# A graph layer on one core: the lower tiles of A by a crossbar transfer instead of TensorE

## Chip, cores and metric

The kernel runs on one core of a Trainium2 chip. The metric is the device time of one execution, in microseconds (us). The kernel before takes 1323.56 us, the median of three runs (1323.56 to 1324.42).

## What is computed

For each of 8 batches of 1024 nodes with 512 features, in float32:

```python
h = relu(layernorm(x))
z_l = h @ W_lang.T;  z_g = h @ W_grav.T;  v = h @ W_V.T
zn  = z_l / max(norm(z_l), EPS)
A_l = max(zn @ zn.T, 0) * not_eye
d2  = max(sq + sq.T - 2 * z_g @ z_g.T, 0)          # sq: row sums of z_g * z_g
A_g = exp(-d2 / (2 * sigma * sigma)) * not_eye
K_l = (A_l * adj) / max(rowsum(A_l * adj), EPS)     # and K_g likewise
K   = w_l * K_l + (1 - w_l) * K_g                   # w_l = sigmoid(gate_logit)
out = x + (K @ v) @ W_O.T
```

A_l and A_g are symmetric, 1024 x 1024. The adjacency adj is not symmetric, and is the same for all batches.

## The kernel before

A matrix of 1024 x 1024 is cut in 8 row tiles (0 to 7) of 128 rows, each in 8 tiles of 128 x 128. L and G name the two matrices A_l and A_g. Each factor of a product is held as a high and a low half in float16, and a product is three passes over them. Weights are prepared once in the head, where W_V and W_O are multiplied together, so that a batch has only z (16 pieces: 2 matrices x 4 x 2), v (8 pieces), the Gram matrices and K times v.

A batch on TensorE runs so: four diagonal pieces; eight v pieces; among these the transpose of a small column block (L998) and four "row" pieces, which spread the norms over all partitions (L1018); twenty off-diagonal pieces of the upper triangle of both matrices (L903). VectorE finishes each upper tile into `tri` (L809), and ScalarE puts exp on the G rows (L625). Then come steps s = 0 to 8. In step s TensorE computes z pieces 2s and 2s+1 of the next batch, brings the lower tiles of row s+2 by transposing the upper tiles of its column in `tri` with an identity (`raws`, L890), for L and for G, and computes product s-1, K's row s-1 times v (L1047). For that product the bank must have been emptied by VectorE: `aggregate` waits for `out_ready` of the row before (L1040).

VectorE in step s of a batch that isn't the last: low half of row s of K (`low_row`, L771), low half of z 2s, mask L of row s+2 (the transposed part from PSUM, L747, the rest from `tri`, L752), low half of z 2s+1, mask G of the same row, four small instructions to the scale `wr` (L758 to L761), the combination of L and G (`combine`, L766), which waits for ScalarE's scaling (L616), and the output s-1 (L876). ScalarE in step s: high half of row s (L612), high halves of two z pieces (L497), scaling of row s+2. The halves of a K row are transposed by crossbar transfers that SP issues (`transposes`, L399); SP also loads x and stores the output. POOL (GpSimd) computes the layernorm scales (`layernorm`, L453 to L460) and one power a batch (L482).

Seven batches run in a loop on each engine (`Fori`), the last one as straight code with other constants (`last`). The order of the pieces stands in `order()`, and where masks, scalings and the first row's halves stand among the off pieces is in `MASK_AT`, `SCALE_AT`, `COMBINE_AT` and `SPLIT0_AT`. The adjacency is loaded whole once (4 MB in `adjm`), and POOL clears its diagonal blocks (L477).

## Time and profile before

| | |
|---|---|
| median of the runs | 1323.56 us |
| time of the profiled execution | 1323.19 us |
| its span, first to last instruction | 1321.4 us |
| TensorE busy | 1292.1 us, 98% |
| VectorE busy | 802.6 us, 61% |
| ScalarE busy | 431.7 us, 33% |
| GpSimd busy | 113.7 us, 9% |
| granted clock of TensorE | 1.00 |
| transfers of the dynamic queue | 106.99 MB, 35.5% of 16 engines |

One row of the table is one engine's busy time as a share of the span. An engine with a small share may still be the one that others wait for in one stage. In the timelines "busy" of a matmul includes the pipeline, so what a matmul takes from TensorE is the distance between two starts. One batch in the loop takes about 160 us.

### The profile page before, as it was taken

How to read it: one execution, taken by the hardware profiler on the slowest of the kernel's cores; microseconds unless marked ns; L12 is line 12 of the kernel's file. 1: busy time of each engine (PE TensorE's matmuls, PEld its weight loads, DVE VectorE, ACT ScalarE, POOL GpSimd, SP SyncE). 2: the span in 40 equal slices, each digit the busy share in tenths (PEclk: the TensorE clock that was granted, in tenths of full speed). 3: DMA queues.
4: the chain of work that ended last, by engine and by line, in shares of the span. 5: the costliest groups of instructions: out<-in, count | busy, mean ns of one | idle time of the engine just before them, and what ended most of it. 6: DMA issues, size and time to landing. Idle time of an engine off the chain costs nothing.

```text
span 1321.4 us, 22384 instructions
## 1 busy us (share of the span) xinstructions
PE 1292.1 (98%) x7995; PEld 708.6 (54%) x7995; DVE 802.6 (61%) x2134; ACT 431.7 (33%) x703; POOL 113.7 (9%) x353
## 2 busy tenths in 40 slices
PE   7999999999999999999999999999999999999998
PEld 4465554655545555555556465564554555546553
DVE  5457774477635676366862677536775367743685
ACT  4334332343214332153321533215332243322231
POOL 4212000210002000030000300003000120000000
PEclk9999999999999999999999999999999999999999
DMA  8014144332534134441444413435044251441037
GB/s 331 4 38 92 33 96 104 89 65 49 105 88 105 40 65 96 101 102 25 87 85 118 89 24 80 96 98 96 17 99 93 82 96 32 96 96 33 17 64 160
DMA packets 225445, 108.58 MB, mean 82 GB/s; under 512 B 197680, under 2 KB 197680, under 8 KB 225328
## 3 DMA queue, kind: packets, MB, share of 16 engines
q1 hardware_dynamic: 225328, 106.99, 35.5%
q8 instruction: 77, 1.26, 0.4%
q14 instruction: 40, 0.33, 0.1%
HBM read 41.94 MB, written 16.78 MB: 44 GB/s over the span
## 4 chain that ended last, share of the span: by engine, by line
issue 71%; PE 18%; POOL 7%; DVE 2%; ACT 1%; POOLq 1%; DMA 0%; DVEq 0%; ACTq 0%
PE bank L903 12%; PE bank L1047 4%; POOL ln L455 2%; POOL ln L457 1%; POOL ln L460 1%; POOL nrm L482 1%; PE bank L890 1%; POOL ln L453 1%; POOL ln L458 1%; PE bank L949 1%; ACT mask_l L616 1%; DMA tri<-in_L_gnn_W_O_dram 0%; POOL spread L471 0%; DVE mask_l L747 0%; DVE mask_g L747 0%
## 5 line engine op out<-in xcount | busy, mean ns | idle before, releaser
L903 PE MATMUL bank<-zT 128*128 128x128 f16 (+3 forms) x3456 | 382.2, 272 | 5.4 <-issue 5.3
L903 PE MATMUL bank<-hT,W 128*128 128x512 f16 x1536 | 349.1, 379 | 0.0
L903 PEld LDWEIGHTS bank<-zT 128*128 128x128 f16 x3456 | 258.6, 98 | 128.6 <-issue 8.5
L1047 PE MATMUL bank<-v,KT 128*128 128x512 f16 x1152 | 256.1, 379 | 0.0
L903 PEld LDWEIGHTS bank<-hT,W 128*128 128x128 f16 x1536 | 150.0, 98 | 168.5 <-issue 0.6
L1047 PEld LDWEIGHTS bank<-v,KT 128*128 128x128 f16 x1152 | 112.7, 98 | 128.9 <-issue 0.2
L903 PE MATMUL bank<-W,hT 128*128 128x512 f16 x768 | 173.4, 379 | 0.0
L497 ACT ACTIVATE zT<-bank 128x512 f16<-128x512 f32 x128 | 75.2, 593 | 293.2 <-PE bank L903 293.2
L648 DVE TENSOR_TENSOR zT<-bank,zT 128x512 f16<-128x512 f32 x128 | 88.2, 689 | 121.9 <-ACT zT L497 121.7
L809 DVE SCALAR_TENSOR_TENSOR tri<-bank,col,rows 128x512 f32<-128x512 f32 (+3 forms) x160 | 93.5, 588 | 68.4 <-PE bank L903 67.0
L616 ACT ACTIVATE mask_l<-mask_l,wr 128x1024 f32<-128x1024 f32 x64 | 73.5, 1148 | 170.2 <-DVE wr L761 170.2
L903 PEld LDWEIGHTS bank<-W,hT 128*128 128x128 f16 x768 | 73.0, 98 | 79.6
L766 DVE SCALAR_TENSOR_TENSOR mask_l<-mask_g,wr,mask_l 128x1024 f32<-128x1024 f32 x64 | 82.1, 1283 | 52.2 <-ACT mask_l L616 51.5
L625 ACT ACTIVATE tri<-tri,beta 128x1024 f32<-128x1024 f32 (+3 forms) x64 | 49.6, 775 | 178.8 <-DVE tri L809 178.7
L876 DVE SCALAR_TENSOR_TENSOR xr<-bank,vun,xr 128x512 f32<-128x512 f32 x64 | 47.9, 748 | 94.6 <-PE bank L1047 85.5
L482 POOL TENSOR_TENSOR nrm<-sq,half_pos 128x8 f32<-128x8 f32 x8 | 13.2, 1647 | 938.3 <-DVE mask_l L781 938.3
L1047 PE MATMUL bank<-v,rows 128*128 128x512 f16 x384 | 85.5, 379 | 1.1 <-DVE xr L876 1.1
L890 PE MATMUL bank<-ident,tri 128*128 128x128 f32 x496 | 73.0, 278 | 8.5 <-DMA tri<-in_L_gnn_W_O_dram 6.5
L648 DVE TENSOR_TENSOR v<-bank,v 128x512 f16<-128x512 f32 x64 | 44.2, 691 | 57.8 <-ACT v L497 56.9
L890 PEld LDWEIGHTS bank<-ident,tri 128*128 128x128 f32 x496 | 61.8, 143 | 28.4 <-issue 6.7
L502 ACT ACTIVATE KT<-KT,ln 128x512 f32<-128x512 f32 x56 | 45.2, 807 | 53.7 <-POOL ln L460 53.7
L1047 PEld LDWEIGHTS bank<-v,rows 128*128 128x128 f16 x384 | 37.5, 98 | 44.9 <-DVE xr L876 1.6
(102 smaller groups left out, 908.2 us busy)
## 6 DMA issues: line engine op xcount, KB each, us to landing
xr<-in_x_dram SPq DMA_DIRECT2D x64, 256.0 KB, 2.8
out_dram<-xr SPq DMA_DIRECT2D x64, 256.0 KB, 2.2
KT<-in_x_dram SPq DMA_DIRECT2D x56, 256.0 KB, 3.7
...
```

Of the source, the lines that this page charges most:

```text
L455: k = step(nc.gpsimd.tensor_tensor(s[:, 0:1], s[:, 0:1], half_neg[:, :], ALU.pow))
L497: nc.scalar.activation(split_target(kind, k, HI), split_source(kind, where), ACT.Copy).then_inc(hi_ready[kind], 1)
L502: nc.scalar.activation(t, t, ACT.Relu, bias=ln[:, i, 3:4], scale=ln[:, i, 1:2]).then_inc(h_ready, 1)
L616: nc.scalar.activation(masked(L, i), masked(L, i), ACT.Copy, scale=wr[:, i % 2, L:L + 1]).then_inc(lscaled, 1)
L625: nc.scalar.activation(t, t, ACT.Exp, scale=beta[:, 0:1]).then_inc(exp_ready, 1)
L648: nc.vector.tensor_tensor(split_target(kind, k, LO), split_source(kind, where), split_target(kind, k, HI), ALU.subtract).then_inc(lo_ready ...
L766: nc.vector.scalar_tensor_tensor(masked(L, i), masked(G, i), wr[:, i % 2, G:G + 1], masked(L, i), ALU.mult, ALU.add).then_inc(k_ready, 1)
L809: return nc.vector.scalar_tensor_tensor(tri_at(m, i, j, n), src, col[:, m, i:i + 1], rows[:, m, j * P:(j + n) * P], op, op)
L876: nc.vector.scalar_tensor_tensor(xr[:, i % 2, :], product_bank(i, last)[:, :], vun[:, 0:1], xr[:, i % 2, :], ALU.mult, ALU.add).then_inc(o ...
L890: return nc.tensor.transpose(dst, src, ident[:, :])
L903: last = nc.tensor.matmul(dst, lhs(pl), rhs(pr), start=at == 0, stop=at == n - 1)
L1047: last = nc.tensor.matmul(product_bank(i, last_batch)[:, :], KT_of[i % KN][:, pl, j, :], v[:, pr, j, :], start=at == 0, stop=at == T * len ...
```

## The change

Seven batches get the lower tiles of A in another way. POOL takes tile column i of `tri` apart: the two 16-bit halves of each float32 element go into two planes (`split_planes`). SP sends each matrix's planes through the crossbar in one transfer (`transpose_planes`), and ScalarE puts the halves together again in the row's mask buffer (`merge_planes`). VectorE masks in place there, from SBUF, and TensorE's transposes remain in the last batch only. To make room, the adjacency is no longer kept whole: two buffers hold one row tile each, loaded again in each batch, with the diagonal cleared by POOL each time. `tri` is laid out so that the column tiles of the first four rows stand at an even distance. The column transpose and the row pieces come later among the v pieces. All loops are unrolled.

```diff
@@ -53,7 +54,11 @@
     HALF = N // BANK
     HB = BANK // P
     ZT = 2 * KC * HALF
-    ROW_AT = [sum(T - r for r in range(i)) for i in range(T + 1)]
+    TILES = T * (T + 1) // 2
+    def tile_at(i, j):
+        return T * i + j if i < T // 2 else T * T - (T + 1) * i + j
...
@@ -85,7 +90,8 @@
     V_LATE = 4
-    H_BEHIND, ROW_BEHIND = 2, 3
+    H_BEHIND, COLT_AT = 2, 4
+    ROWS_AT = {5: (0, 1), 6: (2,), 7: (3,)}
@@ -99,8 +105,7 @@
                 if k >= H_BEHIND:
                     seq.append(("h", k - H_BEHIND))
-                if 0 <= k - ROW_BEHIND < RW:
-                    seq.append(("row", k - ROW_BEHIND))
+                seq += [("row", r) for r in ROWS_AT.get(k, ())]
...
@@ -126,11 +131,13 @@
     RAW1_AT = 8
     MASK_AT = {5: (0, L), 7: (0, G), 9: (1, L), 11: (1, G)}
+    MERGE_AT = {6: (L, 1), 8: (G, 1), 14: (L, 2), 16: (G, 2)}
     SCALE_AT = {8: 0, 12: 1}
     COMBINE_AT = {13: 0}
     SPLIT0_AT = {True: 14, False: 17}
     PM = 4
+    AB = 2
     KT_DMA = 2 * 16
...
@@ -153,11 +160,13 @@
         ident16 = sb("ident16", [P, P], BF16)
         spread = sb("spread", [P, 2 * T, P], BF16)
         W = [sb(f"W{i}", [P, 2, KC, D], F16) for i in range(3)]
-        adjm = sb("adjm", [P, T, N])
+        adjm = sb("adjm", [P, AB, N])
         hT = sb("hT", [P, 2, KC, N], F16)
         zT = [sb(f"zT{m}", [P, 2, KC, N], F16) for m in (L, G)]
         v = sb("v", [P, 2, T, D], F16)
-        tri = sb("tri", [P, 2, ROW_AT[T] * P])
+        tri = sb("tri", [P, 2, TILES * P])
+        plane = sb("plane", [P, 2, 2 * (T - 1) * P], U16)
+        planeT = sb("planeT", [P, 2, 2 * (T - 1) * P], U16)
         mask_l = sb("mask_l", [P, 3, N])
         mask_g = sb("mask_g", [P, 2, N])
...
             return KT_DMA * nth(len(range(i % KN, T, KN)), b, i // KN)
+        def adj_turn(b, i):
+            return (b * T + i) % AB, (b * T + i) // AB + 1
+        def planes_of(buffer, m, i):
+            return buffer[:, m, 0:2 * i * P].rearrange("p (w j n) -> p w j n", w=2, j=i)
+        def halves(ap):
+            return ap.rearrange("p j (n w) -> p w j n", w=2)
+        def column(m, i):
+            t = tri[:, m, :].bitcast(U16).rearrange("p (t f) -> p t f", t=TILES)
+            n = min(i, T // 2)
+            groups = [(0, n, halves(t[:, i:i + T * (n - 1) + 1:T, :]))]
+            for j in range(T // 2, i):
+                groups.append((j, 1, halves(t[:, tile_at(j, i):tile_at(j, i) + 1, :])))
+            return groups
         def batch_of(kind, b):
...
@@ -377,7 +410,15 @@
             load_w(1)
             sp.dma_start(gs[:, 0:1], bass.AP(gate_logit.tensor, 0, [[0, P], [1, 1]])).then_inc(gs_loaded, 16)
             sp.dma_start(gs[:, 1:2], bass.AP(log_sigma.tensor, 0, [[0, P], [1, 1]])).then_inc(gs_loaded, 16)
-            sp.dma_start(adjm[:, :, :], adj.rearrange("(t p) m -> p t m", p=P)).then_inc(adj_loaded, 16)
+            def load_adj(b, i):
+                n, turn = adj_turn(b, i)
+                if turn > 1:
+                    sp.wait_ge(wr_ready, b * T + i - AB + 1)
+                sp.dma_start(adjm[:, n, :], adj[i % T * P:(i % T + 1) * P, :]).then_inc(adj_loaded[n], 16)
+            for i in range(AB):
+                load_adj(0, i)
             for i in range(2):
                 load_xr(0, i)
...
+                def transpose_planes(m, i):
+                    if i > 1:
+                        sp.wait_ge(merged[m], nth(T - 1, b, i - 2))
+                    sp.wait_ge(planes_ready[m], nth(T - 1, b, i - 1))
+                    sp.sem_inc(plane_begun, 1)
+                    sp.dma_start_transpose(planeT[:, m, 0:2 * i * P].rearrange("p (c n) -> p c n", n=P),
+                                           plane[:, m, 0:2 * i * P]).then_inc(plane_landed[m], 16)
+                for i in range(AB, 2 * AB):
+                    if not last:
+                        for m in (L, G):
+                            transpose_planes(m, i - 1)
+                    load_adj(b, i)
                 lag = KN if last else 2
                 for s in range(T + lag):
                     if s >= lag:
                         store(b, s - lag)
+                    if last:
+                        for i in {2: (4, 5), 3: (6,), 4: (7,)}.get(s, ()):
+                            load_adj(b, i)
                     if s < T:
                         transposes(s)
+                    if not last and s + 3 < T:
+                        for m in (L, G):
+                            transpose_planes(m, s + 3)
                     if s >= lag:
                         next_xr(s - lag)
-            with sp.Fori(0, B - 1) as b:
+                    if not last and s + 2 * AB < T + AB:
+                        load_adj(b, s + 2 * AB)
+            for b in range(B - 1):
                 batch(b, False)
             batch(B - 1, True)
...
                                         base=-2 * T * q, pattern=[[-1, 2 * T], [0, P]],
                                         channel_multiplier=1).then_inc(spread_step, 1)
-            pool.wait_ge(adj_loaded, 16)
-            for i in range(T):
-                d = adjm[:, i, i * P:(i + 1) * P]
+            def clear_diagonal(b, i):
+                n, turn = adj_turn(b, i)
+                pool.wait_ge(adj_loaded[n], 16 * turn)
+                d = adjm[:, n, i % T * P:(i % T + 1) * P]
                 nc.gpsimd.affine_select(out=d, in_=d, compare_op=ALU.not_equal, fill=0.0, base=0,
-                                        pattern=[[-1, P]], channel_multiplier=1).then_inc(adj_ready, 1)
+                                        pattern=[[-1, P]], channel_multiplier=1).then_inc(adj_ready[n], 1)
+            for i in range(AB):
+                clear_diagonal(0, i)
+            def split_planes(b, m, i):
+                if i > 1:
+                    pool.wait_ge(plane_landed[m], 16 * nth(T - 1, b, i - 2))
+                if m == L:
+                    pool.wait_ge(off_done, nth(OFF, b, off_piece(L, i - 1, i)))
+                else:
+                    pool.wait_ge(exp_ready, nth(T, b, i - 1))
+                for j, n, words in column(m, i):
+                    ins = nc.gpsimd.tensor_copy(planes_of(plane, m, i)[:, :, j:j + n, :], words)
+                ins.then_inc(planes_ready[m], 1)
             def batch(b, last):
                 pool.wait_ge(sq_ready, nth(1, b, 0))
@@ -484,8 +564,13 @@
                     steps[0] = 0
                     for i in range(T):
                         layernorm(b + 1, i)
-            with pool.Fori(0, B - 1) as b:
+                for i in range(AB, T if last else T + AB):
+                    if not last and i <= T:
+                        for m in (L, G):
+                            split_planes(b, m, i - 1)
+                    clear_diagonal(b, i)
+            for b in range(B - 1):
                 batch(b, False)
             batch(B - 1, True)
...
@@ -580,6 +665,8 @@
                             make_h(b + 1, k + 1, xl[:, (k + 1) % XL, :])
                     if kind == "off" and ends_row(k):
                         exp_row(b, off_pieces[k][1])
+                    if kind == "off" and k in MERGE_AT and not last:
+                        merge_planes(b, *MERGE_AT[k])
                     if kind == "off" and k in SCALE_AT:
                         scale_language(b, SCALE_AT[k])
                     if kind == "off" and k == SPLIT0_AT[last]:
@@ -600,6 +687,9 @@
                             high("z", b + 1, k, where["z", k][0])
                     if s + ahead < T:
                         scale_language(b, s + ahead)
+                    if s + 3 < T and not last:
+                        for m in (L, G):
+                            merge_planes(b, m, s + 3)
             def high_row(b, last, i):
                 act.wait_ge(k_ready, nth(T, b, i))
...
                 nc.scalar.activation(kn_of[i % 2][:, HI, :], masked(L, i), ACT.Copy).then_inc(k_hi, 1)
+            def merge_planes(b, m, i):
+                act.wait_ge(plane_landed[m], 16 * nth(T - 1, b, i - 1))
+                if m == L and i > 2:
+                    act.wait_ge(k_split, nth(T, b, i - 3))
+                if m == G and i > 1:
+                    act.wait_ge(k_ready, nth(T, b, i - 2))
+                nc.scalar.activation(halves(masked(m, i)[:, 0:i * P].bitcast(U16).rearrange("p (j f) -> p j f", j=i)),
+                                     planes_of(planeT, m, i), ACT.Copy).then_inc(merged[m], 1)
             def scale_language(b, i):
...
@@ -625,7 +725,7 @@
                 nc.scalar.activation(t, t, ACT.Exp, scale=beta[:, 0:1]).then_inc(exp_ready, 1)
             act.wait_ge(scal_ready, 1)
-            with act.Fori(0, B - 1) as b:
+            for b in range(B - 1):
                 batch(b, False)
             batch(B - 1, True)
...
@@ -730,8 +830,6 @@
             for k in range(KC):
                 low_weights(2, k, wvo[:, k, :])
             link(nc.vector.tensor_scalar_mul(vun[:, :], wun[:, 2:3], 1.0 / K_SCALE))
-            dve.wait_ge(adj_ready, T)
             link(nc.vector.memset(part[:, :, :, :], 0.0))
...
@@ -739,18 +837,26 @@
                 if m == L and i > 2:
                     dve.wait_ge(k_split, nth(T, b, i - 3))
+                turn = adj_turn(b, i)
+                if m == L:
+                    dve.wait_ge(adj_ready[turn[0]], turn[1])
+                row = adjm[:, turn[0], :]
                 scalar, op = ((0.0, ALU.max), (1.0, ALU.min))[m]
+                if i > 0 and not last:
+                    dve.wait_ge(merged[m], nth(T - 1, b, i - 1))
+                    nc.vector.scalar_tensor_tensor(masked(m, i)[:, 0:i * P], masked(m, i)[:, 0:i * P], scalar,
+                                                   row[:, 0:i * P], op, ALU.mult, accum_out=part[:, i, m, 0:1])
                 for piece, (pm, pi, j, n) in enumerate(raw_pieces):
-                    if (pm, pi) == (m, i):
-                        dve.wait_ge(raw_full, nth(RAW, b, piece))
+                    if (pm, pi) == (m, i) and last:
+                        dve.wait_ge(raw_full, piece + 1)
                         nc.vector.scalar_tensor_tensor(masked(m, i)[:, j * P:(j + n) * P], raw_at(piece, last)[0][:, 0:n * P], scalar,
-                                                       adjm[:, i, j * P:(j + n) * P], op, ALU.mult,
+                                                       row[:, j * P:(j + n) * P], op, ALU.mult,
                                                        accum_out=part[:, i, m, j // HB:j // HB + 1]).then_inc(raw_masked, 1)
                 if m == G:
                     dve.wait_ge(exp_ready, nth(T, b, i))
                 ins = nc.vector.scalar_tensor_tensor(masked(m, i)[:, i * P:N], tri_at(m, i, i, T - i), scalar,
-                                                     adjm[:, i, i * P:N], op, ALU.mult, accum_out=part[:, i, m, 2:3])
+                                                     row[:, i * P:N], op, ALU.mult, accum_out=part[:, i, m, 2:3])
                 if m == G:
...
@@ -1021,7 +1127,7 @@
                     if kind == "off":
                         m, i, j, n = off_pieces[k]
                         gram(m, i, j, n, bank_[:, 0:n * P]).then_inc(full["off"], 1)
-                        if k == RAW1_AT:
+                        if k == RAW1_AT and last_batch:
                             raws(L, 1)
                             raws(G, 1)
...
                         z_next(2 * s)
-                        if s + ahead < T:
+                        if s + ahead < T and last_batch:
                             raws(L, s + ahead)
                     for k in z_behind(s):
                         z_next(k)
-                    if s + ahead < T:
+                    if s + ahead < T and last_batch:
                         raws(G, s + ahead)
                     if s > 0:
                         aggregate(s - 1)
-            with pe.Fori(0, B - 1) as b:
+            for b in range(B - 1):
                 batch(b, False)
             batch(B - 1, True)
```

First, ScalarE from the end of step 0 to step 1 (kn and rows are the buffers of the high half, zT is z). Before:

```order
L616 ACTIVATE mask_l<-mask_l,wr 128x1024 [waits wr_ready]
L612 ACTIVATE rows<-mask_l 128x1024 [waits k_ready]
L496 REGISTER_ALU
L497 ACTIVATE zT<-bank 128x512 [waits z_full]
L496 REGISTER_ALU
L497 ACTIVATE zT<-bank 128x512 [waits z_full]
L616 ACTIVATE mask_l<-mask_l,wr 128x1024 [waits wr_ready]
```

And now:

```order
L716 ACTIVATE mask_l<-mask_l,wr 128x1024 [waits wr_ready]
L711 ACTIVATE mask_l<-planeT 128x2x384 [waits k_split,plane_landed0]
L711 ACTIVATE mask_g<-planeT 128x2x384 [waits k_ready,plane_landed1]
L702 ACTIVATE rows<-mask_l 128x1024 [waits k_ready]
L582 ACTIVATE zT<-bank 128x512 [waits z_full] x2
L716 ACTIVATE mask_l<-mask_l,wr 128x1024 [waits wr_ready]
```

Two merges stand between the scaling of a row and the high half of the row before it.

POOL before has nothing behind the layernorm of the eighth tile but the loop's branch and the power of the next batch. Now it has this at the middle of a batch, where the copies of columns 4, 5 and 6 follow one another (plane is the split buffer, adjm a row tile of the adjacency):

```order
L542 AFFINE_SELECT adjm<-adjm 128x128 [waits adj_loaded0]
L557 COPY plane<-tri 128x1024 [waits off_done,plane_landed0]
L557 COPY plane<-tri 128x1024 [waits exp_ready,plane_landed1]
L542 AFFINE_SELECT adjm<-adjm 128x128 [waits adj_loaded1]
L557 COPY plane<-tri 128x2x512 [waits off_done,plane_landed0]
L557 COPY plane<-tri 128x2x128
L557 COPY plane<-tri 128x2x512 [waits exp_ready,plane_landed1]
L557 COPY plane<-tri 128x2x128
L542 AFFINE_SELECT adjm<-adjm 128x128 [waits adj_loaded0]
```

Each column's copies stand behind the clearing of the row tile of the same number, and so behind its load.

TensorE among the v pieces (W,hT is a v piece, ident,col_part the column transpose, colT,spread a row piece), before:

```order
L998 MATMUL bank<-ident,col_part 128x128 [waits colpart_ready]
L895 REGISTER_ALU
L903 MATMUL bank<-W,hT 128x512 [waits diag_copied]
L903 MATMUL bank<-W,hT 128x512 x11
L895 ISA
L1018 MATMUL bank<-colT,spread 128x128 [waits v_lo]
L1018 MATMUL bank<-colT,spread 128x128 x3
```

And now:

```order
L1009 MATMUL bank<-W,hT 128x512 [waits diag_copied]
L1009 MATMUL bank<-W,hT 128x512 x11
L1104 MATMUL bank<-ident,col_part 128x128 [waits colpart_ready]
L1009 MATMUL bank<-W,hT 128x512 [waits v_lo]
L1009 MATMUL bank<-W,hT 128x512 x11
L1009 MATMUL bank<-W,hT 128x512 [waits v_lo]
L1009 MATMUL bank<-W,hT 128x512 x11
L1124 MATMUL bank<-colT,spread 128x128 [waits v_lo,colT_ready]
L1124 MATMUL bank<-colT,spread 128x128 x3
L1124 MATMUL bank<-colT,spread 128x128 [waits v_lo]
L1124 MATMUL bank<-colT,spread 128x128 x3
```

The column transpose stands one v piece later, and the first row piece two.

On SP, the transfers of the planes of column s+3 stand behind those of K's row s, and the load of row tile s+4 behind them.

## Rows read from the trace of the kernel before

**Rows 1.** The page: busy and a costly group; then what TensorE waited for.

```profile
PE 1292.1 (98%) x7995; PEld 708.6 (54%) x7995; DVE 802.6 (61%) x2134; ACT 431.7 (33%) x703; POOL 113.7 (9%) x353
...
L890 PE MATMUL bank<-ident,tri 128*128 128x128 f32 x496 | 73.0, 278 | 8.5 <-DMA tri<-in_L_gnn_W_O_dram 6.5
...
PE bank L998 <- DVE col_part L803: 6.8, 7, 1.0
...
PE bank L903 <- issue: 5.3, 6, 1.1
```

**Rows 2.** Timeline of TensorE: start us, us, engine, line, operation, count, [idle before].

```profile
736.16 0.23 PE L998 MATMUL bank<-ident,col_part 128*128 128x128 bf16 x1 [0.97 <-DVE col_part L803]
...
750.09 19.63 PE L903 MATMUL bank<-zT 128*128 128x512 f16 x108
...
809.44 5.34 PE L1047 MATMUL bank<-v,KT 128*128 128x512 f16 x24
...
820.89 5.34 PE L1047 MATMUL bank<-v,rows 128*128 128x512 f16 x24
...
840.33 0.93 PE L890 MATMUL bank<-ident,tri 128*128 128x128 f32 x7
841.09 2.75 PE L903 MATMUL bank<-hT,W 128*128 128x512 f16 x12
...
854.80 5.34 PE L1047 MATMUL bank<-v,rows 128*128 128x512 f16 x24
```

**Rows 3.** Timeline of VectorE in the steps.

```profile
798.69 1.22 DVE L771 TENSOR_TENSOR rows<-mask_l,rows 128x1024 f16<-128x1024 f32 x1
...
807.41 1.21 DVE L771 TENSOR_TENSOR kn<-mask_l,kn 128x1024 f16<-128x1024 f32 x1
...
815.48 0.74 DVE L876 SCALAR_TENSOR_TENSOR xr<-bank,vun,xr 128x512 f32<-128x512 f32 x1
816.14 1.21 DVE L771 TENSOR_TENSOR rows<-mask_l,rows 128x1024 f16<-128x1024 f32 x1
```

**Rows 4.** Timeline of ScalarE in the steps.

```profile
796.30 1.15 ACT L616 ACTIVATE mask_l<-mask_l,wr 128x1024 f32<-128x1024 f32 x1 [3.36 <-DVE wr L761]
...
813.09 1.15 ACT L616 ACTIVATE mask_l<-mask_l,wr 128x1024 f32<-128x1024 f32 x1 [3.30 <-DVE wr L761]
814.15 1.04 ACT L612 ACTIVATE rows<-mask_l 128x1024 f16<-128x1024 f32 x1
```

**Rows 5.** Groups of ScalarE by form: busy, mean ns | idle before.

```profile
L625 ACT ACTIVATE tri<-tri,beta 128x1024 f32<-128x1024 f32 x8 | 9.2, 1148 | 25.8 <-DVE tri L809 25.8
...
L625 ACT ACTIVATE tri<-tri,beta 128x768 f32<-128x768 f32 x8 | 7.5, 935 | 28.2 <-DVE tri L809 28.2
```

**Rows 6.** SP's timeline; half-microsecond windows (clock, DMA share, GB/s last); DMA issues.

```profile
787.79 2.61 SPq L399 DMA_TRANSPOSE KT<-kn  x2
...
789.50:790.00 0.50, 0.50 (x6) 0.25 (x4) 0.50 (x3) 0.00 (x0) 0.00 (x0) 1.00 1.15 206
...
xr<-in_x_dram SPq DMA_DIRECT2D x64, 256.0 KB, 2.8
...
KT<-kn SPq DMA_TRANSPOSE x48, 3.3
```

**Rows 7.** POOL's instructions by line; then POOL and VectorE at two moments.

```profile
L471 POOL TENSOR_SCALAR_AFFINE_SELECT spread<-spread 128x2048 bf16<-128x2048 bf16 x3 | 6.0, 2008 | 0.8 <-POOL spread L471 0.5
...
L477 POOL TENSOR_SCALAR_AFFINE_SELECT adjm<-adjm 128x128 f32<-128x128 f32 x8 | 2.0, 295 | 0.0
...
743.09 0.68 DVE L654 TENSOR_TENSOR kn<-KT,kn 128x512 f16<-128x512 f32 x1
743.16 0.66 POOL L460 TENSOR_TENSOR ln<-mv,ln 128x1 f32<-128x1 f32 x1
...
L460 POOL TENSOR_TENSOR ln<-mv,ln x64: 191/191/657, 12.7 to 1076.3; 128x1 f32<-128x1 f32 x64
...
84.02 1.66 POOL L482 TENSOR_TENSOR nrm<-sq,half_pos 128x8 f32<-128x8 f32 x1 [43.27 <-DVE mask_l L781]
...
85.23 0.29 DVE L781 SCALAR_TENSOR_TENSOR mask_g<-tri,ident 128x128 f32<-128x128 f32 x1 [1.29 <-ACT tri L557]
```

16 lines of the change are left out of this document (10 added, 6 removed).

## The prediction

> **What bounds the kernel now.** I read the page's busy line and the list of what TensorE waited for first [rows 1]: TensorE is busy 98% of the span, and in the seven non-last batches it stands still only about 0.9 us at six loop branches (5.3 us together) and about 1 us at the column transpose (6.8 us). So TensorE's own work is the bound, and any instruction taken from it is worth its time, as long as nobody else comes late. Next I read TensorE's timeline in the second half of a batch (787 to 876 us), where z pieces, tile transposes and the products of row i ("product i") alternate [rows 2]. Then I read VectorE and ScalarE there, for how late they may become [rows 3, 4]. VectorE makes a row of K in 8.7 us (low part of row 2 starts at 807.41, of row 3 at 816.14), TensorE takes 11.4 us a step (products 1 and 2 start at 809.44 and 820.89). That difference is all the cover that the change has.
>
> **What is removed.** The page counts 496 transposes from tri [rows 1]; 48 are weights, 56 belong to each batch. The change takes away those of seven batches, 392. Their price is not the mean of one (278 ns, pipelined) but start to start: seven transposes begin at 840.33 and the next z piece at 841.09, so 0.76 / 7 = 0.109 us each [rows 2]. 56 x 0.109 = 6.1 us a batch, 42.7 us in all. The loops' branches go too: 5.3 us [rows 1]; the instructions are the same number per batch, so I take nothing against it. Its bounds are 0 to 5.3 us.
> The column transpose moves from before v piece 3 to before v piece 4. TensorE waits 0.97 us for it at 736.16 [rows 2], and a v piece takes 2.6, so that wait goes: 6.8 us over seven batches [rows 1]. The row pieces come later for it, two at once behind v 5, whose copies (0.58 us each) stand ahead of v 6 on ScalarE. The first off piece takes v 6's bank: I put its release at 749.3, where TensorE, 0.97 earlier than 750.09, would be at 749.1. So 0.2 us comes back: 5.4 us saved, between 0 and 6.8. Together 42.7 + 5.3 + 5.4 = 53.4 us, if nothing comes late. VectorE's masking reads the same elements (one instruction fewer for rows 5 to 7); I take 0 for it.
>
> **What is added to the chain of a row.** The three new stages of tile column i are POOL's split (2 x i x 128 elements for each of the two matrices), a crossbar transfer of 2i blocks for each, and ScalarE's merge of the same elements for each. What they do to the period of a row is seen from its dependences. VectorE in a step: low part of row s, masks of row s+2, then it waits for ScalarE's scaling, combines, finishes output s-1, and starts the low part of row s+1. From the start of the low part to the scaling is 813.09 - 807.41 = 5.68 us, from there to the next low part 816.14 - 813.09 = 3.05 us [rows 3, 4]. In the changed program ScalarE has both merges of row s+3 between the scaling and the high part of row s+1, for which VectorE's low part waits. So 3.05 becomes 1.06 (scaling, start to start) + 2m + 1.08 (high part and the signal).
>
> The merge's m: ScalarE takes 1148 ns for 1024 f32 elements and 935 for 768 [rows 5], so 0.83 ns an element. Start to start that is 0.85, 1.06, 1.27, 1.49 and 1.70 us for i = 3 to 7. No row shows ScalarE at 16 bits with a split destination; an f16 destination is 0.1 us cheaper at 1024 elements [rows 4], which makes 0.8 us a batch less; twice the element time would make 9.4 more, rival 3's time and over. I take the f32 price, the nearest row.
>
> The period becomes 7.82 + 2m: 9.9, 10.4, 10.8 and 11.2 us with the merges of rows 4, 5, 6 and 7. The first low part (row 1) shifts from 798.69 to 796.30 + 1.06 + 1.70 + 1.08 = 800.14, the next to 810.1, 820.4, 831.2 and 842.5. Product i+1 must wait for output i (one bank), which VectorE writes 5.68 + 3.1 = 8.8 us after the low part of row i+1 begins: 808.9, 818.9, 829.2, 840.0 and 851.2 for products 1 to 5. TensorE without its transposes could start product 1 at 809.44 - 20 x 0.109 = 807.3, and one each 10.4 us: product 5 at 854.80 - 6.1 = 848.7. It therefore waits 1.6 us before product 1 and 0.8 us more before product 5: **2.4 us a batch**, and from then on VectorE has no masks and catches up. That is 16.8 us in seven batches, given back, before any contention.
>
> **The crossbar.** Two transposes of 8 blocks occupy SP for 2.61 us and the engines run at about 206 GB/s while they go; one lands 3.3 us after its issue [rows 6]. That is 0.156 us a block, and 14 blocks 2.2 us. After the low part of row s the queue holds its transpose, then both planes of row s+3: for row 7, 1.25 + 2.2 + 2.2 + about 1.3 to land = 7 us after the low part ends. ScalarE starts its scaling 4.5 us after that same end, the first merge at 5.6 and the second at 7.3 us. So the transfers are covered, by 0.3 us only. The row tiles of the adjacency (512 KB) come behind them, by the x tile's 2.8 us and the extra bytes about 3.5 us to landing; the next split stands behind this load, because POOL clears the diagonal first.
>
> **POOL and VectorE together.** POOL has 2.01 us for 2048 two-byte elements and 0.29 us for 128 [rows 7], so 0.89 ns an element and 0.18 us of start: 1.1 us for the 1024-element copy of each plane, 2.3 us for all four copies of row 7. No row shows a strided copy. The order of events puts the split of row s+4 just where VectorE starts the low part of row s+1: for row 4, the scale factor of row 2 is out at 796.3 [rows 4], the tile lands at 799.7, the diagonal is clear at 800.0, the first copy runs 800.0 to 801.1, and VectorE wants row 1 at 800.14.
>
> Do two such instructions share the memory? The trace shows one direction. POOL's L460 takes 0.19 us elsewhere and 0.66 us at 743.16, ending when VectorE's L654, which reads two operands from SBUF, ends [rows 7]. The other direction it shows only where it proves little: three VectorE instructions with two SBUF operands start inside POOL's 1.66 us power at 84.02 and aren't held [rows 7]. But that instruction reads 8 elements. Nothing shows a long copy. The bounds are: VectorE never held (0), or held by both large copies of rows 4 to 7 for all their length (4 x 2 x 1.1 = 8.8 us a batch). For row 4 the times above give 0.96 us for the low part (801.1 - 800.14); the second large copy follows at about 802.3, when VectorE is at low z, and holds its mask from 802.85 to 803.4, 0.5 us. That is 1.5 us where the copies win the race, and nothing where the low part starts first; I take 1.1 us for each of the four steps, 4.4 us a batch, the middle of the bounds.
> The Trainium skill ("SBUF — State Buffer", section "SBUF: two separate sides") calls the shared port pair an exclusive lock held for the whole instruction, also by a GpSimd instruction against a VectorE one with two SBUF inputs. By that rule VectorE is held 1.5 us a step or more, 6 us a batch, and the sum would be 1329 us; the trace agrees for POOL's 0.66 us and does not for the three instructions inside the power.
> Its page "GPSIMD Engine Reference", section 3.1, measures 769 ns for 512 elements in a tight loop. That is 1.5 ns an element against the 0.89 of the row here, and by it the time would be rival 3's; no run here shows a copy.
>
> **Sum.** The profiled execution took 1323.2 us (span 1321.4 and 1.8 around it; the median of the runs is 1323.56, which is the same). 1323.2 - 53.4 + 7 x (2.4 + 4.4) = 1323.2 - 53.4 + 47.6 = **1317.4 us**, 0.5% less than before. The last batch keeps TensorE's transposes; its adjacency tiles are loaded two rows ahead, 3.5 us against steps of 6 us and more of VectorE, so 0.
>
> **Rivals.** (1) *No sharing trouble.* The merges cost their 2.4 us a batch and nothing else does: 1323.2 - 53.4 + 16.8 = 1286.6 us, clearly faster. For it: three instructions inside the power, and 0.89 ns an element. Against it: 0.19 us becoming 0.66. It decides where VectorE's low part keeps its 1.2 us while a copy runs, and the copy its 1.1.
> (2) *Only POOL yields.* VectorE is never held, but the copies give way and the planes come late. For row 7 they would be ready at 835.2 and the queue free at 835.9; if POOL gives way to 3.3 us of the low part and the masks (1.2 and 2.6), the second is ready at 838.5, which less the 0.3 of cover is 2.3 us late. Rows 6 and 5, whose copies are 0.8 and 1.6 us shorter, I put at 1.5 and 0.6: 4.4 us a batch, the same time as the forecast by another way. The 0.66 us row is exactly this. I count it with the forecast; the traces tell them apart.
> (3) *VectorE is held to the full, slower than before.* If VectorE waits for both large copies of rows 4 to 7, 8.8 us a batch, or if a strided copy costs 1.5 to 2 times the row's price and it waits for half of that: 1323.2 - 53.4 + 7 x (2.4 + 8.8) = 1348.2 us. The place is the low part and the masks behind POOL's copies; it passes the old time from 7.6 us of waits a batch (53.4 / 7), that is 5.2 us of holding, 1.3 a step. For it: row 4's own times give 1.5 us. Against it: once VectorE is late by one copy, the next low part no longer meets it.
> (4) *Everything covered:* 1269.8 us. Against it stands the 1.6 us before product 1, which follows from rows alone.
>
> **Chances.** Forecast and rival 2 together 46%, with their own range 1305 to 1331; rival 1 23%; rival 3 27%; rival 4 4%. No change is what a measurement can't tell, 0.2% or 2.6 us: 1320.9 to 1326.2. Of the forecast's 46% I give 30 below that, 9 within and 7 above; rivals 1 and 4 are faster; of rival 3, 3 within. So faster 0.57, same 0.12, slower 0.31. The range leaves out rival 4 and a part of rivals 1 and 3: 1281 to 1346.
>
> **What would show it.** In the changed profile: 392 fewer transposes and no branch gaps; TensorE waiting in the second half of each batch for VectorE's output, first before product 1 and 5 to 8 us a batch in all; no wait at the column transpose; ScalarE's merges of 0.9 to 1.8 us; POOL's large copies near 1.1 us. If VectorE's low part or masks start exactly at a copy's end, or are longer than 1.2 us, the holding is real. If the copies are stretched instead, rival 2. If TensorE waits under 3 us a batch, rival 1; over 8, rival 3. I'd be wrong in the mechanism if TensorE waited in the first half of a batch, where VectorE has spare time, or for z pieces.

## The result and the profile after

The changed kernel takes 1342.69 us (median of four, 1340.08 to 1344.07) against 1323.99 us for the kernel before (four runs, 1323.56 to 1325.26): a ratio of 1.014, 95% interval 1.0124 to 1.0155. It is 1.4% slower; the forecast was 0.5% faster. The profiled execution took 1340.08 us.

First the page of the changed kernel, its span and busy line. It answers to [rows 1] and to the table of before.

```profile
span 1338.4 us, 20040 instructions
...
PE 1266.5 (95%) x7603; PEld 664.0 (50%) x7603; DVE 831.1 (62%) x2050; ACT 544.5 (41%) x801; POOL 303.3 (23%) x591
```

TensorE has 392 matmuls fewer (7995 to 7603), yet the span is 17 us longer, and its busy share fell from 98% to 95%. What it waited for:

```profile
PE bank L1153 <- DVE xr L982: 52.7, 32, 3.2
...
PE bank L1009 <- ACT rows L661: 3.9, 7, 0.6
```

The waits at the column transpose and at the branches [rows 1] are gone. In their place stand 52.7 us before products (L1153), for the output that VectorE takes from their bank (L982), and 3.9 us for the row copies (L661). Next the products (L1153) in TensorE's timeline of the first batch, products 0 to 5, against [rows 2]:

```profile
155.92 5.34 PE L1153 MATMUL bank<-v,KT 128*128 128x512 f16 x24
...
168.82 7.04 PE L1153 MATMUL bank<-v,KT 128*128 128x512 f16 x24 [2.38 <-DVE xr L982]
...
180.88 5.34 PE L1153 MATMUL bank<-v,rows 128*128 128x512 f16 x24
...
192.17 5.35 PE L1153 MATMUL bank<-v,KT 128*128 128x512 f16 x24 [0.77 <-DVE xr L982]
...
205.67 5.35 PE L1153 MATMUL bank<-v,KT 128*128 128x512 f16 x24 [2.97 <-DVE xr L982]
...
218.52 5.35 PE L1153 MATMUL bank<-v,rows 128*128 128x512 f16 x24 [2.31 <-DVE xr L982]
```

A product and two z pieces between two rows make 10.4 us. The waits come first before product 1, as forecast, and then before products 3, 4 and 5. Product 1 also lasts 7.04 us instead of 5.34. The windows of this stretch (clock, DMA share and GB/s last) say why:

```profile
166.40:168.80 2.40, 0.05 (x1) 0.00 (x0) 1.95 (x2) 2.40 (x3) 0.00 (x0) 1.00 0.74 218
168.80:172.30 3.50, 3.48 (x11) 1.36 (x12) 2.15 (x3) 2.27 (x4) 3.02 (x4) 0.68 0.94 117
172.30:175.80 3.50, 3.50 (x15) 1.53 (x14) 3.50 (x8) 0.00 (x0) 1.39 (x2) 0.84 0.75 150
```

TensorE stood still, and then the granted clock was at the lower level (1.2 GHz) for part of the product: 0.68 and 0.84 on the mean of the two windows. Eight products of the execution last 7.04 us, 8 x 1.7 = 13.6 us. The mean granted clock is 0.989, where before it was 1.00. The prediction has no term for that.

ScalarE, from the scaling of one row to that of the row after the next (L716 scaling, L711 merge, L702 high part), against [rows 4]:

```profile
188.98 1.15 ACT L716 ACTIVATE mask_l<-mask_l,wr 128x1024 f32<-128x1024 f32 x1 [6.07 <-DVE wr L867]
190.04 1.91 ACT L711 ACTIVATE mask_l<-planeT 128x1536 uint16<-128x1536 uint16 x1
192.21 1.93 ACT L711 ACTIVATE mask_g<-planeT 128x1536 uint16<-128x1536 uint16 x1 [0.25 <-DMA planeT<-plane]
194.00 1.03 ACT L702 ACTIVATE kn<-mask_l 128x1024 f16<-128x1024 f32 x1
...
202.49 1.15 ACT L716 ACTIVATE mask_l<-mask_l,wr 128x1024 f32<-128x1024 f32 x1 [6.50 <-DVE wr L867]
203.54 2.19 ACT L711 ACTIVATE mask_l<-planeT 128x1792 uint16<-128x1792 uint16 x1
206.49 2.21 ACT L711 ACTIVATE mask_g<-planeT 128x1792 uint16<-128x1792 uint16 x1 [0.76 <-DMA planeT<-plane]
208.57 1.03 ACT L702 ACTIVATE rows<-mask_l 128x1024 f16<-128x1024 f32 x1
```

The order is the forecast one, the merges aren't: they last 1.91 and 2.19 us (1.8 and 2.1 from start to start) where the prediction had 1.49 and 1.70 start to start, and two of these four wait for their planes. By form, ScalarE's groups give the price:

```profile
L711 ACT ACTIVATE mask_l<-planeT 128x1792 uint16<-128x1792 uint16 x7 | 15.3, 2188 | 0.0
...
L711 ACT ACTIVATE mask_l<-planeT 128x1024 uint16<-128x1024 uint16 x7 | 9.3, 1332 | 0.0
...
L711 ACT ACTIVATE mask_l<-planeT 128x256 uint16<-128x256 uint16 x7 | 3.3, 475 | 0.0
```

(2188 - 1332) / 768 = 1.11 ns an element, against the 0.83 of [rows 5].

VectorE and POOL where row 4's copies begin, then the two copies (shortest/median/longest ns):

```profile
158.81 3.02 POOL L557 COPY plane<-tri 128x1024 uint16<-128x1024 uint16 x2
...
159.07 1.85 DVE L877 TENSOR_TENSOR rows<-mask_l,rows 128x1024 f16<-128x1024 f32 x1 [1.49 <-ACT rows L702]
160.85 0.68 DVE L748 TENSOR_TENSOR zT<-bank,zT 128x512 f16<-128x512 f32 x1
161.45 0.78 DVE L847 SCALAR_TENSOR_TENSOR mask_l<-mask_l,adjm 128x384 f32<-128x384 f32 x1
...
L557 POOL COPY plane<-tri x2: 1036/1537/2038, 158.8 to 159.8; 128x1024 uint16<-128x1024 uint16 x2
```

The first copy takes 1.04 us, to 159.85. VectorE's low part began at 159.07 and lasts 1.85 us instead of the 1.2 of [rows 3]: 0.63 longer, of 0.78 that the copy still had to run. It ends at 160.92, and the second copy, begun at 159.85, ends at 161.89, 0.97 later, about one copy's own time. So the two took turns, whole instructions at a time.
The Trainium skill ("SBUF — State Buffer", section "SBUF: two separate sides") calls the shared port pair an exclusive lock that is held for the whole instruction. This trace agrees, within 0.15 us: VectorE's instruction is 0.63 us longer where the copy had 0.78 left, and the second copy about 1.0 longer where VectorE had 1.07 left.

### The profile page after: what moved, and what is told of

It is laid out like the page before. It is cut to its first block, busy times and chain, and to the rows that moved or that the text cites. A ratio compares the mean times of both kernels' runs of the same rounds, so it can differ in the third digit from the quotient of the medians.

```text
span 1338.4 us, 20040 instructions
## 1 busy us (share of the span) xinstructions
PE 1266.5 (95%) x7603; PEld 664.0 (50%) x7603; DVE 831.1 (62%) x2050; ACT 544.5 (41%) x801; POOL 303.3 (23%) x591
## 4 chain that ended last, share of the span: by engine, by line
PE 38%; issue 27%; DVE 13%; POOL 11%; ACT 7%; DMA 3%; SPq 1%; POOLq 0%; ACTq 0%; DVEq 0%
PE bank L1009 27%; PE bank L1153 10%; POOL plane L557 8%; DMA planeT<-plane 2%; DVE v L748 2%; DVE zT L748 1%; ACT KT L587 1%; DVE stats L762 1%; ACT mask_g L711 1%; DVE mask_l L847 1%; DVE mask_g L847 1%; POOL ln L518 1%; ACT rows L702 1%; PE bank L1055 1%; DVE mask_l L858 1%
## 5 line engine op out<-in xcount | busy, mean ns | idle before, releaser
L1009 PE MATMUL bank<-hT,W 128*128 128x512 f16 x1536 | 341.1, 379 | 0.0
L1153 PE MATMUL bank<-v,KT 128*128 128x512 f16 x1152 | 268.3, 392 | 41.1 <-DVE xr L982 41.1
L1153 PEld LDWEIGHTS bank<-v,KT 128*128 128x128 f16 x1152 | 113.6, 100 | 191.1 <-DVE xr L982 51.9
L716 ACT ACTIVATE mask_l<-mask_l,wr 128x1024 f32<-128x1024 f32 x64 | 73.5, 1148 | 249.0 <-DVE wr L867 249.0
L1009 PE MATMUL bank<-W,hT 128*128 128x512 f16 x768 | 170.4, 379 | 3.9 <-ACT rows L661 3.9
L557 POOL COPY plane<-tri 128x256 uint16<-128x256 uint16 (+3 forms) x182 | 163.5, 936 | 41.8 <-ACT tri L725 38.9
L542 POOL TENSOR_SCALAR_AFFINE_SELECT adjm<-adjm 128x128 f32<-128x128 f32 x64 | 30.9, 484 | 592.6 <-DMA adjm<-in_adj_dram 592.6
L582 ACT ACTIVATE zT<-bank 128x512 f16<-128x512 f32 x128 | 70.8, 584 | 138.1 <-PE bank L1009 138.1
L872 DVE SCALAR_TENSOR_TENSOR mask_l<-mask_g,wr,mask_l 128x1024 f32<-128x1024 f32 x64 | 82.3, 1285 | 52.1 <-ACT mask_l L716 51.4
L982 DVE SCALAR_TENSOR_TENSOR xr<-bank,vun,xr 128x512 f32<-128x512 f32 x64 | 47.8, 747 | 89.5 <-PE bank L1153 85.3
L1153 PE MATMUL bank<-v,rows 128*128 128x512 f16 x384 | 87.3, 385 | 11.6 <-DVE xr L982 11.6
L877 DVE TENSOR_TENSOR rows<-mask_l,rows 128x1024 f16<-128x1024 f32 x32 | 45.7, 1429 | 51.8 <-ACT rows L702 51.8
L877 DVE TENSOR_TENSOR kn<-mask_l,kn 128x1024 f16<-128x1024 f32 x32 | 42.4, 1325 | 41.0 <-ACT kn L702 41.0
L1153 PEld LDWEIGHTS bank<-v,rows 128*128 128x128 f16 x384 | 37.1, 99 | 60.8 <-DVE xr L982 17.3
```

Of the source, the lines that this page charges most:

```text
L542: nc.gpsimd.affine_select(out=d, in_=d, compare_op=ALU.not_equal, fill=0.0, base=0, pattern=[[-1, P]], channel_multiplier=1).then_inc(adj_ ...
L557: ins = nc.gpsimd.tensor_copy(planes_of(plane, m, i)[:, :, j:j + n, :], words)
L582: nc.scalar.activation(split_target(kind, k, HI), split_source(kind, where), ACT.Copy).then_inc(hi_ready[kind], 1)
L716: nc.scalar.activation(masked(L, i), masked(L, i), ACT.Copy, scale=wr[:, i % 2, L:L + 1]).then_inc(lscaled, 1)
L872: nc.vector.scalar_tensor_tensor(masked(L, i), masked(G, i), wr[:, i % 2, G:G + 1], masked(L, i), ALU.mult, ALU.add).then_inc(k_ready, 1)
L877: nc.vector.tensor_tensor(kn_of[i % 2][:, LO, :], masked(L, i), kn_of[i % 2][:, HI, :], ALU.subtract).then_inc(k_split, 1)
```

## The experiments

Each time is set against runs of the kernel before on the same chip: 1322.83 us for 1, 2, 3 and 5; 1324.77 for 4, 6, 7 and 8; 1324.84 for 9 and 10. My theory after the result: the row's chain on ScalarE and VectorE is too long, by the merges' true price and POOL's copies, and TensorE's clock falls after some of the waits. The rivals were a cost of the unrolled code, the moved column transpose, and the crossbar.

**1. Only the unrolling** (kernel before; the edit is shown for TensorE, the other four engines have the same).

```diff
-            with pe.Fori(0, B - 1) as b:
+            for b in range(B - 1):
```

> The kernel before with its loops unrolled and nothing else. Theory: the six branch gaps of TensorE (5.3 us) go, 1318.3 us against 1323.6. Rival: other engines or instruction loading take their place, 1323.6 us or more.

1316.32 us (1314.27 to 1316.48), ratio 0.9946 [0.9932, 0.996]: 6.5 us less. By the interval it is 5.3 to 9.0 us, so the forecast's 5.3 isn't excluded, and the long programs cost nothing that shows.

**2. That and the later column transpose.**

```diff
-    H_BEHIND, ROW_BEHIND = 2, 3
+    H_BEHIND, COLT_AT = 2, 4
+    ROWS_AT = {5: (0, 1), 6: (2,), 7: (3,)}
...
-                if 0 <= k - ROW_BEHIND < RW:
-                    seq.append(("row", k - ROW_BEHIND))
+                seq += [("row", r) for r in ROWS_AT.get(k, ())]
...
-        return T - V_LATE - 1 if last else ROW_BEHIND
+        return T - V_LATE - 1 if last else COLT_AT
```

> The kernel before, unrolled, and with the column transpose and the row pieces in the changed kernel's places. Theory, by the trace of the changed kernel: the 6.8 us of waits at the column transpose go and 3.9 us of waits for the copies of the row pieces come, so 2.9 us less than the unrolled kernel, 1315.4 us. The prediction had 5.4 us less. Rival: no difference, the first half of a batch is bound elsewhere.

1313.86 us (1312.19 to 1314.37), ratio 0.9926 [0.9912, 0.994]: 2.5 us less than experiment 1. The two intervals overlap, but the traces agree with it: the wait at the column transpose, 6.1 us in experiment 1 (6.8 in [rows 1]), is gone, and more than half came back in another place:

```profile
PE bank L903 <- ACT rows L576: 3.8, 7, 0.5
```

In its timeline a piece behind the second group of row pieces waits for their copy:

```profile
742.65 2.76 PE L903 MATMUL bank<-W,hT 128*128 128x512 f16 x12 [0.54 <-ACT rows L576]
```

It is a v piece (W,hT) that waits, for a bank that a row piece's copy empties.

**3. The changed kernel without POOL's long copies.** What it leaves out of the lower tiles stands in the expectation.

```diff
+            nc.gpsimd.memset(plane[:, :, :], 0)
...
-                for j, n, words in column(m, i):
-                    ins = nc.gpsimd.tensor_copy(planes_of(plane, m, i)[:, :, j:j + n, :], words)
+                ins = nc.gpsimd.tensor_copy(plane[:, m, 0:8], tri[:, m, 0:4].bitcast(U16))
```

> The changed kernel, whose POOL copies only 8 elements of a column for each matrix, so that the planes hold nothing of use; transfers, merges and masks stay. Theory (POOL's copies hold VectorE by about 4.9 us a batch): VectorE's low parts and masks go back to their old lengths, TensorE's waits for the output fall from 52.7 to about 20 us and most of the slow-clock products go: about 1300 us. Rival (the merges alone make the rows late): no more than 5 us less than the changed kernel's 1342.7.

1311.42 us (1309.96 to 1311.63), ratio 0.991 [0.9894, 0.9926]: the copies cost 31.3 us. That is between my theory's 1300 us and the rival's 1337.7 and over, since TensorE still waits for far more than the 20 us that I expected:

```profile
PE bank L1153 <- DVE xr L982: 35.3, 30, 1.9
```

That is 5.0 us a batch where the prediction had 2.4 for the case without any sharing. Its granted clock is 1.000, and no product of the seven batches lasts 7 us. The rows of K in the first batch show how the period comes out:

```profile
161.24 1.23 DVE L877 TENSOR_TENSOR rows<-mask_l,rows 128x1024 f16<-128x1024 f32 x1 [1.48 <-ACT rows L702]
171.45 1.23 DVE L877 TENSOR_TENSOR kn<-mask_l,kn 128x1024 f16<-128x1024 f32 x1 [1.39 <-ACT kn L702]
182.30 1.23 DVE L877 TENSOR_TENSOR rows<-mask_l,rows 128x1024 f16<-128x1024 f32 x1 [2.02 <-ACT rows L702]
193.66 1.26 DVE L877 TENSOR_TENSOR kn<-mask_l,kn 128x1024 f16<-128x1024 f32 x1 [2.54 <-ACT kn L702]
206.09 1.23 DVE L877 TENSOR_TENSOR rows<-mask_l,rows 128x1024 f16<-128x1024 f32 x1 [3.58 <-ACT rows L702]
```

The distances are 10.2, 10.9, 11.4 and 12.4 us. The prediction's formula, 7.82 + 2m, with the measured merges (1.2, 1.5, 1.8 and 2.1 start to start) gives 10.2, 10.8, 11.4 and 12.0. The formula was right within 0.1 us in the first three, and in the fourth ScalarE waits 0.4 us for row 7's planes; m was not. VectorE's busy time here is 796.9 us against 831.1 in the changed kernel: 34.2 us of holding, 4.9 a batch.

**4. The changed kernel with merges of one tile only.**

```diff
+            nc.gpsimd.memset(mask_l[:, 2, :], 0.0)
...
-                nc.scalar.activation(halves(masked(m, i)[:, 0:i * P].bitcast(U16).rearrange("p (j f) -> p j f", j=i)),
-                                     planes_of(planeT, m, i), ACT.Copy).then_inc(merged[m], 1)
+                nc.scalar.activation(halves(masked(m, i)[:, 0:P].bitcast(U16).rearrange("p (j f) -> p j f", j=1)),
+                                     planes_of(planeT, m, i)[:, :, 0:1, :], ACT.Copy).then_inc(merged[m], 1)
```

> The changed kernel, whose merges put only the first tile of a row together (256 elements, about 0.47 us each) and leave the rest of the row's lower tiles out. Theory (the chain of a row is scaling, two merges, high part, low part): the period falls by 1.5 to 3.4 us for rows 4 to 7, TensorE's waits for the output nearly vanish and with them the slow clock: 1275 to 1285 us. Rival (POOL's holding is what makes the rows late): 1320 us or more.

1310.24 us (1307.57 to 1312.98), ratio 0.989 [0.9862, 0.9918]: 32.5 us less, but not the 1275 to 1285 that I expected. 34.2 us of waits stay. ScalarE's timeline shows what took the merge's place:

```profile
189.54 0.48 ACT L712 ACTIVATE mask_l<-planeT 128x256 uint16<-128x256 uint16 x1
191.83 0.49 ACT L712 ACTIVATE mask_g<-planeT 128x256 uint16<-128x256 uint16 x1 [1.81 <-DMA planeT<-plane]
192.19 1.03 ACT L703 ACTIVATE kn<-mask_l 128x1024 f16<-128x1024 f32 x1
```

The merge takes 0.48 us and then ScalarE waits 1.81 for the other plane. ScalarE waits 43.9 us for planes in this run, 4.7 in the changed kernel: a short merge can't begin before its planes. The copies are one reason why the planes are late, but not the only one; without copies as well (experiment 9) ScalarE still waits 38.3 us for them.

**5. The changed kernel with 27 matmuls more per batch in TensorE's waits** (banks that nobody reads there).

```diff
+    FILL = {1: 10, 3: 3, 4: 9, 5: 5}
...
+                    if not last_batch and i in FILL:
+                        for q in range(FILL[i]):
+                            nc.tensor.matmul(raw_bank[0][:, :], W[0][:, HI, 0, 0:P], W[0][:, HI, q % KC, :], start=q == 0, stop=q == FILL[i] - 1)
```

> The changed kernel with 27 more matmuls of 512 columns in each of seven batches (10, 3, 9 and 5 ahead of products 1, 3, 4 and 5), into a bank that nobody reads, where TensorE waits for the output. Theory (eight products at the granted clock of 1.2 GHz after a wait cost 1.7 us each): the clock stays at 1.00 and the time falls by 8 to 13 us, to about 1331 us, though TensorE does more. Rival (the waits alone explain the loss): the same 1342.7 or up to 7 x 1 us more where the fill is longer than the wait.

1336.45 us (1334.81 to 1337.61), ratio 1.0105 [1.0089, 1.0121]: by the medians 6.2 us faster than the changed kernel, by the ratios 0.35% or 4.6 us, although it does more. I had expected 8 to 13 us. The granted clock is 1.000 and no product lasts 7 us:

```profile
166.19 2.32 PE L1148 MATMUL bank<-W 128*128 128x512 f16 x10
168.73 5.35 PE L1157 MATMUL bank<-v,KT 128*128 128x512 f16 x24 [0.22 <-DVE xr L983]
```

So the lower clock is real and costs about 5 us net. The rest of its 13.6 us only took the place of waits that would have come behind it: here the waits before products are 20.1 us and the 189 added matmuls about 41 (an estimate, a product's 24 take 5.2 from start to start), together 61 us, 8 more than the 52.7 waited in the changed kernel and 5 less than those with the 13.6 (66.3).

**6. The changed kernel with two banks for the products in all batches.**

```diff
-            return raw_bank[2] if last and i % 2 == 1 else kv_bank
+            return raw_bank[2] if i % 2 == 1 else kv_bank
...
-                    turns = 2 if last_batch else 1
+                    turns = 2
```

> The changed kernel with two banks for the products in all batches, so that product i waits for output i-2 and not i-1. Theory: product 1 waits no more, but products 4 to 6 then wait for their transposed rows, 6 to 7 us a batch where 7.5 are waited and 1.9 lost to the clock now: 1315 to 1330 us. Rival (the single bank is the whole cause): 1280 us.

1317.41 us (1316.39 to 1324.41), ratio 0.9946 [0.9928, 0.9964]: 25.3 us less than the changed kernel, so the single bank is a large part of its loss. As expected the wait changes its name, and it gets shorter, 40.0 us for all waits before products in the profiled execution, which is the slowest of the five:

```profile
PE bank L1153 <- DMA rows<-rows: 23.4, 7, 4.4
PE bank L1153 <- DMA KT<-kn: 14.9, 9, 2.1
```

TensorE now waits for K's row itself. The row is late with two banks too, and the single bank makes a late row dearer. Five products still lasted 6.7 to 8.3 us in this execution, at a mean granted clock of 0.992.

**7. The changed kernel with ScalarE in another order**: scaling of row s+2, at once the high part of row s+1, and a merge behind each of the two z pieces, one step later.

```diff
-                        if s > 0:
-                            high_row(b, last, s)
                         high("z", b + 1, 2 * s, where["z", 2 * s][0])
+                        if s > 0 and s + 2 < T:
+                            merge_planes(b, L, s + 2)
...
+                    if not last and s > 0 and s + 2 < T:
+                        merge_planes(b, G, s + 2)
                     if s + ahead < T:
                         scale_language(b, s + ahead)
-                    if s + 3 < T and not last:
-                        for m in (L, G):
-                            merge_planes(b, m, s + 3)
+                    if not last and s + 1 < T:
+                        high_row(b, last, s + 1)
```

> The changed kernel with ScalarE in another order: in a step the high part of the next row comes right behind the scaling, and the merges of row s+2 stand behind the high halves of z 2s and z 2s+1. Theory: the merges leave the chain, the period of a row falls back to 8.7 us and POOL's holding, about 10 us, under TensorE's 10.4: waits under 1 us a batch, clock 1.00, 1273 to 1285 us. Rival (the merges or planes now come late for the masks, since ScalarE waits for z pieces ahead of them): 1310 us or more.

1285.4 us (1283.51 to 1286.59), ratio 0.9703 [0.9684, 0.9722]: 57 us less than the changed kernel, with the same instructions. ScalarE's timeline in it:

```profile
166.74 1.15 ACT L717 ACTIVATE mask_l<-mask_l,wr 128x1024 f32<-128x1024 f32 x1 [4.58 <-DVE wr L868]
167.79 1.04 ACT L703 ACTIVATE kn<-mask_l 128x1024 f16<-128x1024 f32 x1
168.74 0.58 ACT L582 ACTIVATE zT<-bank 128x512 f16<-128x512 f32 x1
169.22 1.34 ACT L712 ACTIVATE mask_l<-planeT 128x1024 uint16<-128x1024 uint16 x1
170.43 0.56 ACT L582 ACTIVATE zT<-bank 128x512 f16<-128x512 f32 x1
170.89 1.35 ACT L712 ACTIVATE mask_g<-planeT 128x1024 uint16<-128x1024 uint16 x1
176.56 1.15 ACT L717 ACTIVATE mask_l<-mask_l,wr 128x1024 f32<-128x1024 f32 x1 [4.32 <-DVE wr L868]
```

The merges (1.34 us, no cheaper) lie in time in which ScalarE used to wait for the scale. The periods of rows 2 to 5 in this batch are 10.2, 9.8, 10.3 and 9.8 us, below TensorE's 10.4, and the next is 12.7, because ScalarE waits 1.8 and 1.1 us for row 7's planes. So 13.6 us of waits stay, twice what I expected, and the time lies just over my 1285; the clock is 1.0.

**8. Both, 6 and 7.**

> The order of a_first and two product banks together. Theory: where a_first still waits for the output, this doesn't; within 5 us of a_first or up to 10 us less. Rival: the single bank doesn't matter once the merges are off the chain, same as a_first.

1273.76 us (1273.26 to 1274.3), ratio 0.9618 [0.9601, 0.9636]. It beats both kernels: 3.8% less than before, and 11.6 us less than experiment 7, a little more than the 10 that I had allowed. TensorE waits 4.7 us before products in the whole run, besides the 4.1 for the row copies.

**9. Copies and merges both short** (edits 3 and 4).

> The changed kernel with both costs of the middle of a batch taken off at once: POOL copies only 8 elements per column into the planes instead of 2 x i x 128, and ScalarE merges only the first tile (256 elements, 0.47 us) of each row. Left out: most of the lower tiles of A, so the output is not the reference's. Question: without the copies alone 35.3 us of waits stayed, without the merges' length alone 34.2 us. If each stayed only because the other one held the row (the merge waits for planes that POOL's stretched copies make late, and the row waits for merges 1.11 ns an element long), both away must bring nearly all: the row's period is then 7.8 + 2 x 0.5 = 8.8 us against TensorE's 10.4, waits under 8 us, and the time near 1323.2 - 42.7 - 6.5 - 2.5 + up to 8 = 1272 to 1280 us. Rival: the crossbar transfers themselves (1.25 us a transpose of 8 blocks, up to 4.5 us for two matrices' planes in SP's queue) hold the row. Then ScalarE still waits for planes before rows 5, 6 and 7, TensorE keeps 15 us of waits or more, and the time stays over 1287 us.

1273.94 us (1273.64 to 1276.12), ratio 0.9619 [0.9603, 0.9636], and in TensorE's list:

```profile
PE bank L1154 <- DVE xr L983: 3.7, 8, 1.2
```

31.3 us for the copies alone, 32.5 for the merges alone, 68.8 for both: the two together are nearly the whole loss (by the ratios 30, 33 and 69), for rival 4 of the prediction, everything covered, stands only 4 us lower. The rival, that the crossbar alone keeps 15 us of waits, falls. But ScalarE still waits for planes in it, even before row 7,

```profile
199.91 0.49 ACT L712 ACTIVATE mask_g<-planeT 128x256 uint16<-128x256 uint16 x1 [2.33 <-DMA planeT<-plane]
```

and the periods are not the 8.8 us that I expected but 8.7, 10.9, 10.3 and 11.1 in the first batch. The transfers of the planes, and what goes before them (in the queue the row's own transposes, on POOL the wait for the load of the row tile), do lengthen the row, to about TensorE's 10.4 us; so little is over that TensorE waits 0.5 us a batch.

**10. Edit 8 with POOL's short copies.**

> The best order so far (ScalarE gives the next row's high part first and merges behind the z pieces; two product banks) with POOL's copies cut to 8 elements per column. Left out: most of the lower tiles of A, so the output is not the reference's. With the copies that order takes 1273.8 us and TensorE waits 4.1 us for ScalarE's row copies and 3.7 for a row's transfer. If the copies still cost anything on the path that sets the end, this takes 2 to 8 us less (1266 to 1272). If VectorE and the transfers have enough slack there, POOL's sharing costs nothing although its copies and VectorE's rows are stretched as before: 1272 to 1275 us.

1270.88 us (1269.88 to 1272.12), ratio 0.96 [0.9584, 0.9616]. VectorE's busy time falls from 835.4 to 798.6 us, so it is held for 36.8 us in kernel 8 as well, more than in the changed kernel. There that costs 2.9 us, in the changed kernel 31. What the copies cost is decided by the slack of the chain, not by the holding.

## Why the prediction was wrong

In the profiled execution, with the terms of the prediction beside what the runs showed:

| term | forecast | shown | by |
|---|---|---|---|
| transposes | -42.7 | about the same | below |
| loop branches | -5.3 | -6.5 | experiment 1 |
| column transpose | -5.4 | -2.5 | experiment 2 |
| merges, waits of a product | +16.8 | +35.3 | experiment 3 |
| POOL and VectorE, waits | +30.8 | +17.4 | 52.7 - 35.3 |
| lower clock | no term | +13.6, net about 5 | 8 x 1.7; experiment 5 |

1323.2 - 42.7 - 6.5 - 2.5 + 52.7 + 13.6 = 1337.8 us, against 1340.1; 2.3 us are without an owner, which is near what two runs of one kernel differ by. The POOL row is a subtraction, not a measurement of the holding: it holds all that the copies add to the waits. The transposes were not run alone. Experiment 9 bounds them: its profiled execution took 1276.12 us and its median is 1273.94, so 47 to 50.9 us less than before; less 9.0 for the unrolling and the transpose and with 3.7 of waits added, 42 to 46 us.

**Right.** 392 transposes at their start-to-start price; branches and column-transpose waits gone; the chain through ScalarE and its formula; waits for the output, first before product 1; POOL's large copy at 1.04 us (1.1 forecast). The holding is real: 4.9 us a batch of VectorE's time, 4.4 forecast, though the forecast counted four steps' large copies and the 4.9 is the difference of VectorE's whole busy time. That the copies cost 31.3 us where 30.8 was forecast is luck: 17.4 of it are waits, and nearly all the rest is the clock (13.6), for which there was no term. The last batch has no term, as said.

**Wrong, the step that failed: "I take the f32 price, the nearest row."** The merge costs 1.11 ns an element, not 0.83. It stands twice in the period, so with formula and measured m the rows need 10.2, 10.8, 11.4 and 12.0 us instead of 9.9, 10.4, 10.8 and 11.2. TensorE's 10.4 us had just covered the first two of the forecast; now the excess is -0.2 + 0.4 + 1.0 + 1.6 = 2.8, and with the wait before product 1 (1.6 + 0.1) and 0.4 by which row 7's planes make its period 12.4, that is 4.9 a batch. Experiment 3 measured 5.0. That is 18.5 us more than forecast (35.3 - 16.8), 2.8 of it (7 x 0.4) from row 7's planes; the merge's price alone so adds about 15.7 us and puts the sum at 1333.1, over the stated range's 1331; the errors of the POOL term (13.4 too much) and of the clock (13.6 without a term) happen to cancel. I had named twice the element time and its 9.4 us a batch as a bound (a wrong sum: by the formula it is 2 x (0.85 + 1.06 + 1.27 + 1.49 + 1.70) = 12.7), and then took the lower price as if the two ends were equally harmless. They weren't: below TensorE's 10.4 us a longer merge costs nothing, above it all of it, in every later row.

**Wrong, the cover of 0.3 us for the crossbar.** Row 7's planes come 0.76 us late, row 6's 0.25: the chain of waits (start us, us, what) that ends at row 7's low part goes through them. The 2.06 us of "issue" are the merge.

```profile
196.40 5.99 POOL plane L557 x8
...
202.46 4.01 DMA planeT<-plane
...
206.51 2.06 issue
208.57 1.04 ACT rows L702
```

Row 7's eight copies take 6.0 us, where my price was 4.6 (2.3 for each matrix) with nothing for POOL's waits for VectorE, and the planes land 4.0 us after. Rival 2 had 4.4 us a batch for late planes. Here ScalarE waits for them 0.6 us a batch, before the second merge eight times and 4.4 us in all. Even that isn't shown to be POOL's doing: without its copies (experiment 3) ScalarE waits 4.1 us for planes, before the first merge.

```profile
ACT mask_g L711 <- DMA planeT<-plane: 4.4, 8, 0.8
```

**Missing: TensorE's clock.** Of fifteen waits of 2.0 to 3.2 us before a product, eight were followed by a product at the lower clock and seven, up to 2.97 us long, were not. The prediction turned waits into time one for one; here some long waits cost more than their length.

**Wrong, the column transpose.** The wait moved to a v piece's bank, which the row copies empty: 3.8 us came back over seven batches, where I had 1.4 (0.2 a batch) and looked for it at the first off piece.

**The rivals.** The time came near rival 3 (1348.2), and TensorE's loss of 9.5 us a batch (66.3 / 7) is beyond the 8 that I had set as its sign. But its mechanism isn't what happened: VectorE was held 4.9 us a batch, not 8.8. A threshold on the sum of the waits could not tell the rivals apart, since three other terms go into that sum; VectorE's busy time could. Rival 1's state was made by experiment 3 and gave 1311.42, not 1286.6, for the merges. Rival 4's 1269.8 is, with another order and two banks, almost reached (1273.76).

**Open.** Which part of the merge's form makes it dear (16-bit source or destination with gaps). Which waits bring the lower clock. How the copies' 31 us divide between VectorE being held and planes being late: experiment 3 takes away both, and the slow products with them. No run shortens only the transfers or only their queue.
